# Eps term ahead of raw group 0, Pool's input sum behind the first batch norm, late node-network blocks in two more PSUM banks

### What does this kernel compute?

```python
h = relu(layernorm(x))                                  # x: (3125, 256), 53125 edges sorted by dst
agg = segment_sum(edge_weight[:, None] * h[src], dst)   # layer 0
y = agg + eps_weight * h
z = relu(batchnorm(y @ w1.T))
y = relu(batchnorm((z @ w2.T) * deg ** -0.5)) + h
x = x + y
h = relu(layernorm(x))                                  # layer 1
msg = edge_nn(h[src], W_rel[rel], b_rel[rel])           # twice relu(. @ W.T + b)
agg = segment_sum(msg, dst)
i, f, g, o = split(agg @ W_ih.T + b_ih + b_hh)
hn = sigmoid(o) * tanh(sigmoid(i) * tanh(g))
out = x + (relu(relu(hn @ W1.T + b1) @ W2.T + b2) @ W3.T + b3)
```

### What was edited?

The eps term (transposes, scaled copies, VectorE's wait for them) moves ahead of the branch and of raw group 0. VectorE then adds group 0 and normalises raw group 1 at the head of `layer0`. Pool's 16-share sum gets a wait for `s_bn[0]`, the scales of the first batch norm. In layer 1, the three small layers and the write come at later ticks after the gates (5, 8, 11, 12 where it was 4, 6, 8, 9). From the eleventh block on (`LATE_Q`) they use PSUM banks 6 and 2, which the dense rounds have left, and a block's gates wait only for the gate activations of the block before.

```diff
-       (8, 248), (9, 273), (14, 283), (15, 293), (10, 303), (11, 313))
-GATES, LAYER1, LAYER2, LAYER3, WRITE = 0, 4, 6, 8, 9
+       (8, 248), (9, 273), (14, 280), (15, 288), (10, 300), (11, 312))
+LAYER1, LAYER2, LAYER3, WRITE = 5, 8, 11, 12
+LATE_Q = 10
+        def mlp_banks(q):
+            return (6, 2) if q >= LATE_Q else (3, 4)
...
             pool.wait_ge(s_xr, 16 * NB)
+            pool.wait_ge(s_bn[0], 1)
             for n in range(RUNS):
...
-            def eps_term():
-
-                pe.wait_ge(s_h0, T)
-                for t in range(T):
...
+            pe.wait_ge(s_h0, T)
+            for t in range(T):
...
-                    if k == CH - 1 and ordered:
-                        eps_term()
...
-                if q:
+                if q > LATE_Q:
+                    pe.wait_ge(ms["gact"], q)
+                elif q:
                     pe.wait_ge(ms["a2"], q)
                     pe.wait_ge(ms["out"], q)
+                if q == LATE_Q:
+                    pe.wait_ge(d_ev, ROUNDS * WR)
...
                 pe.wait_ge(ms["a2"], q + 1)
+                if q > LATE_Q:
+                    pe.wait_ge(ms["out"], q)
...
-            normal_raw(0)
             act.wait_ge(s_par, 16)
             for t in range(T):
                 act.wait_ge(s_tr, t + 1)
...
+            normal_raw(0)
             normal_raw(1)
...
                 bases = {}
+                if ordered:
+                    dve.wait_ge(s_h0t, T)
+                    add(0, 0, 0, 0)
+                    normalise_raw(1)
+                    one_hots(1, ed[:, 1, 2, :].bitcast(F32), ew[:, 1, :], 0, True)
...
-                        if ordered and g == 0:
-                            dve.wait_ge(s_h0t, T)
-                        if ordered:
+                        if ordered and g:
                             add(g % 2, g // 2, g, 0, WR * sum(t <= k for t in ADD0))
-                        if ordered and g == 0:
-                            normalise_raw(1)
-                            one_hots(1, ed[:, 1, 2, :].bitcast(F32), ew[:, 1, :], 0, True)
...
             def mlp_gates(q):
                 w = rows_of(q)[1]
                 act.wait_ge(ms["gmm"], q + 1)
+                if q > LATE_Q:
+                    act.wait_ge(ms["hn"], q)
...
                 dve.wait_ge(ms["tc"], q + 1)
+                if q > LATE_Q:
+                    dve.wait_ge(ms["w1"], q)
```

More of the change, by code:

```diff
@@ L80 @@
 MLP = ((0, 40), (1, 66), (2, 92), (3, 118), (4, 144), (12, 157), (5, 170), (6, 196), (13, 209), (7, 222),
-       (8, 248), (9, 273), (14, 283), (15, 293), (10, 303), (11, 313))
-GATES, LAYER1, LAYER2, LAYER3, WRITE = 0, 4, 6, 8, 9
+       (8, 248), (9, 273), (14, 280), (15, 288), (10, 300), (11, 312))
+LAYER1, LAYER2, LAYER3, WRITE = 5, 8, 11, 12
+LATE_Q = 10
 MLP_AT = {tick: q for q, (_, tick) in enumerate(MLP)}
+assert MLP[LATE_Q][1] > max(BUILD_AT) + 10
 END = TICKS + 20
@@ L538, in _ @@
             eps_banks = (3, 4, 6, 7)
-            def eps_term():
-                pe.wait_ge(s_h0, T)
-                for t in range(T):
[L544 to L549, removed]
+            pe.wait_ge(s_h0, T)
+            for t in range(T):
+                if t >= len(eps_banks):
+                    pe.wait_ge(s_h0t, t - len(eps_banks) + 1)
+                for h in range(2):
+                    last = pe.transpose(ps[:, eps_banks[t % 4], h * P:(h + 1) * P], h0[:, t, h * P:(h + 1) * P],
+                                        ident)
+                last.then_inc(s_tr, 1)
             free_at_first(pe, s_y[0], s_y[1], s_l2a)
@@ L805, in mlp1 @@
                 for i in range(2):
-                    last = pe.matmul(ps[:, 3, 0:w], m1[:, i, :], cc[:, 2, i, 0:w], start=(i == 0), stop=(i == 1),
+                    last = pe.matmul(ps[:, mlp_banks(q)[0], 0:w], m1[:, i, :], cc[:, 2, i, 0:w], start=(i == 0), stop=(i == 1),
                                      skip_group_check=True)
@@ L812, in mlp2 @@
                 pe.wait_ge(ms["a1"], q + 1)
-                pe.matmul(ps[:, 3, BLK:BLK + w], m2, mm1[:, 0:w], start=True, stop=True,
+                pe.matmul(ps[:, mlp_banks(q)[0], BLK:BLK + w], m2, mm1[:, 0:w], start=True, stop=True,
                           skip_group_check=True).then_inc(ms["w2"], 1)
@@ L818, in mlp3 @@
                 pe.wait_ge(ms["a2"], q + 1)
+                if q > LATE_Q:
+                    pe.wait_ge(ms["out"], q)
                 for a, (row, k) in enumerate(pieces(w)):
-                    last = pe.matmul(ps[0:k, 4, a * D:(a + 1) * D], mm2[:, row:row + k], m3, start=True, stop=True,
+                    last = pe.matmul(ps[0:k, mlp_banks(q)[1], a * D:(a + 1) * D], mm2[:, row:row + k], m3, start=True, stop=True,
                                      skip_group_check=True)
@@ L1084, in mlp_relu @@
                 act.wait_ge(ms[done[0]], q + 1)
-                act.activation(to[:, 0:w], ps[:, 3, bank_at:bank_at + w], ACT.Relu, bias=col(name)
+                act.activation(to[:, 0:w], ps[:, mlp_banks(q)[0], bank_at:bank_at + w], ACT.Relu, bias=col(name)
                                ).then_inc(ms[done[1]], 1)
@@ L1586, in mlp_out @@
                 for a, (_, k) in enumerate(pieces(w)):
-                    last = dve.tensor_tensor(ost[0:k, a, :], ps[0:k, 4, a * D:(a + 1) * D], b3[0:k, :], ALU.add)
+                    last = dve.tensor_tensor(ost[0:k, a, :], ps[0:k, mlp_banks(q)[1], a * D:(a + 1) * D], b3[0:k, :], ALU.add)
                 own.mark(last)
```

### What did one profiled run look like?

One profiled execution on the slowest core, in us unless ns is written; L12 is line 12 of the kernel. 1 busy time (PEld: TensorE's weight loads), 2 busy tenths in 40 slices (PEclk: granted clock), 3 DMA queues, 4 the chain that ended last, 5 costly groups with the idle time before them and its releaser, 6 DMA issues.

```text
span 1027.2 us, 18669 instructions
## 1 busy us (share of the span) xinstructions
PE 863.7 (84%) x6120; PEld 782.9 (76%) x6120; DVE 627.7 (61%) x1978; ACT 513.7 (50%) x1270; POOL 642.1 (63%) x648
## 2 busy tenths in 40 slices
PE   0768999999898898485999589889999899999785
PEld 0557898897797697485999369878987898799773
DVE  7478768768767754466544565665576565656232
ACT  7558757757766753053675254244334434533121
POOL 6747777777777777700010477777777777777730
PEclk9989999999999998786999899999999999999897
DMA  9523333333333337200224447835764685376420
GB/s 332 156 64 101 104 103 104 106 106 103 105 103 103 104 103 232 110 0 26 78 90 140 145 133 212 239 106 165 244 187 114 177 255 170 111 241 209 121 83 25
DMA packets 84702, 138.91 MB, mean 135 GB/s; under 512 B 12950, under 2 KB 64256, under 8 KB 84480
## 3 DMA queue, kind: packets, MB, share of 16 engines
q0 software_dynamic: 29952, 81.83, 27.3%
q1 hardware_dynamic: 54240, 55.72, 17.1%
q10 hardware_dynamic: 416, 0.17, 0.1%
HBM read 121.36 MB, written 16.31 MB: 134 GB/s over the span
## 4 chain that ended last, share of the span: by engine, by line
PE 40%; POOL 25%; DVE 11%; issue 11%; ACT 9%; DMA 3%; DVEq 1%; POOLq 0%; ACTq 0%; SPq 0%
POOL msg L511 25%; PE ps L778 7%; PE ps L797 7%; PE ps L571 5%; PE ps L573 4%; PE ps L733 4%; PE ps L710 4%; PE ps L761 3%; ACT h0t L1073 2%; ACT sel_t L1058 2%; PE ps L806 1%; PE ps L820 1%; PE ps L672 1%; DVE nodes L1565 1%; DMA msg<-message_table,ed 1%
## 5 line engine op out<-in xcount | busy, mean ns | idle before, releaser
L511 POOL DMA_INDIRECT msg<-message_table,ed x312 | 316.9, 1016 | 130.4 <-issue 93.3
L511 POOL DMA_INDIRECT msg<-ln_table,ed x286 | 278.3, 973 | 97.3 <-issue 84.7
L571 PE MATMUL ps<-oh,msg 128*128 128x128 f32 x1248 | 259.9, 290 | 56.7 <-DMA msg<-ln_table,ed 23.4
L571 PEld LDWEIGHTS ps<-oh,msg 128*128 128x128 f32 x1248 | 201.8, 195 | 74.6 <-issue 36.7
L573 PE MATMUL ps<-oh,msg 128*128 128x128 f32 x1248 | 246.4, 280 | 0.0
L573 PEld LDWEIGHTS ps<-oh,msg 128*128 128x128 f32 x1248 | 194.3, 196 | 0.0
L902 ACT ACTIVATE oh<-ohb,ew 128x128 f32<-128x128 bf16 x286 | 104.1, 389 | 24.3 <-DVE ohb L1191 23.9
L778 PE MATMUL ps<-sel_t,mhi 128*128 128x256 f32 x400 | 107.9, 303 | 6.0 <-DVE mlo L1548 5.8
L1067 ACT ACTIVATE mhi<-h0t 128x512 fp32r<-128x512 f32 x100 | 63.3, 633 | 97.9 <-PE ps L778 93.4
L778 PE MATMUL ps<-sel_t,mlo 128*128 128x256 f32 x400 | 99.4, 282 | 0.0
L1548 DVE TENSOR_TENSOR mlo<-h0t,mhi 128x512 fp32r<-128x512 f32 x100 | 69.2, 692 | 48.0 <-ACT mhi L1067 45.7
(11 more groups left out here) (160 smaller groups left out, 1764.3 us busy)
## 6 DMA issues: line engine op xcount, KB each, us to landing
h0t<-message_table SPq DMA_DIRECT2D x100, 256.0 KB, 3.8
xh<-in_x SPq DMA_DIRECT2D x10, 640.0 KB, 8.6
message_table<-h SPq DMA_DIRECT2D x8, 640.0 KB, 4.1
msg<-message_table,ed POOLq DMA_INDIRECT x312, 3.3
msg<-ln_table,ed POOLq DMA_INDIRECT x286, 2.8
layer_out<-xh SPq DMA_DIRECT2D x5, 640.0 KB, 5.6
h0t<-layer_out SPq DMA_DIRECT2D x15, 200.0 KB
out<-h0t SPq DMA_DIRECT2D x15, 200.0 KB
```

Source lines behind the costliest of these rows:

```text
L511: pool.indirect_dma_start(msg[:, k, :], None, table, bass.IndirectOffsetOnAxis(ap=ed[:, g, layer, c:c + 1], axis=0)).then_inc(s_slot[k], 16)
L571: pe.matmul(ps[:, h, 0:P], msg[:, k, 0:P], oh[:, k, :], start=(c == 0), stop=(c == CH - 1), skip_group_check=True)
```

### How long did it take before?

| | |
|---|---|
| median of 3 runs | 1026.0 us |
| the profiled execution | 1029.14 us, span 1027.2 us |
| busy: TensorE, weight loads | 863.7 us (84%), 782.9 us (76%) |
| busy: VectorE, ScalarE, Pool | 627.7 us, 513.7 us, 642.1 us |
| chain that ended last | PE 40%, POOL 25%, DVE 11%, issue 11%, ACT 9%, DMA 3% |
| gathers, layer 0 (L511, 286) | 278.3 us busy, 973 ns each; idle before them 97.3 us, of it issue 84.7 us |
| gathers, layer 1 (L511, 312) | 316.9 us busy, 1016 ns each; idle before them 130.4 us, of it issue 93.3 us |

### What happened to the run time?

New time over old: 0.9925, so faster.

The changed kernel took 1019.51 us (median of 8 runs, 1015.71 to 1022.12) where the kernel before took 1025.97 us. The ratio is 0.9925 [0.9904, 0.9945]: faster by 0.75%, 7.7 us of 1026, about half of the 16 us that were forecast.

A forecast was written before the change was run, and what follows sets the result against it. The prediction took Pool's gather rate to bound the start and layer 0, and the node network, block after block, the tail. Its sum was 1026 - 10 - 5 + 12 - 13 = 1010 us, range 998 to 1018 us.

The forecast's parts named there:

- Start: Before layer 0: eps copies moved ahead ready raw group 1 about 10 us sooner, removing Pool's idle time: minus 10 us.
- The freed VectorE operation: End of layer 0: the 128x200 operation, held 5.08 us by Pool's sum, falls to a fraction of a microsecond: minus 5 us.
- VectorE held by the moved sum: First batch norm: Pool's 16 shares hold the relation-weight split until they end, stopping the second linear layer: plus 12 us.
- Tail: End of layer 1: gates waiting only for earlier activations let the last gates begin about 995 us: minus 13 us.
- The middle blocks: Layer 1: wider spacing stalls middle blocks for 5 us, named only in the slower case, not in the sum.
- the strongest way to end on the other side: Whole kernel: split held 16 us, middle stalled 5, tail gains 3, start 5: 1034 us; slower by over 0.5%, chance 0.02.

The follow-up runs named there:

- the first four experiments: Changed kernel with eps term put back (0.9955), Pool's wait taken out (0.9958), layer 1's node network put back (0.9917), first ten blocks at old distances (0.9853).
- the last two: Changed kernel with the relation-weight split in two halves (1020.98 us), and with the eps term for only the first 12 of 25 node tiles (1013.95 us).

### Why was the prediction wrong?

The kernel became faster, as forecast, but by 0.75% (7.7 us) instead of 16 us, and 1019.5 us lies above the range of 998 to 1018 us. The main cause is in the node network of layer 1: the late overlap gains about 6.6 us, not 13, and the wider distances that came with it take about as much from the middle blocks. With the distances put back for the first ten blocks alone the kernel took 1011.55 us (ratio 0.9853 [0.9831, 0.9875] against 0.9925 for the change as made), and with the whole node network put back 1018.64 us (0.9917), so the part nets nothing that can be measured. The forecast came as near as it did by luck: its sum of 1010 us holds 12 us for a VectorE held by Pool's moved sum, which did not happen. Without that term the sum is 998 us, 21.5 us below what was measured; the error of 12 us hid part of those on the start and the tail.

The differences below are between ratios to the kernel before, and each carries an uncertainty of 3 to 4 us.

- **Start, forecast minus 10 us, measured about minus 3.** The eps copies were to move ahead of raw group 0. It was right that Pool's idle time of 10.48 us ahead of group 3 of layer 0 would nearly vanish (1.09 us after), and wrong that this is the gain. I took the copies to fit into time in which ScalarE only waited. ScalarE was idle for 6.3 us there; the 25 copies took 9.67 us (25.74 to 35.41 us), so raw group 0's scaling moved from 31.46 to 36.12 us, its first product from 32.63 to 39.22 us, and the Pool gathers that need its slots from 38.71 to 43.79 us, where Pool now stands idle for 5.37 us. Raw group 1's statistics moved from 53.91 to 49.72 us only. With the eps term put back the kernel was 0.30% slower; with half of it left out raw group 0 was on time again at 31.46 us and the kernel took 1013.95 us (ratio 0.9856 against 0.9925).
- **The freed VectorE operation, forecast minus 5 us, measured about minus 3.4.** The mechanism was right: the 128x200 operation fell from 5.08 to 0.26 us. With Pool's wait taken out it took 3.28 us, ending 0.12 us behind Pool's sum, and the kernel was 0.33% slower. In both kernels that run the sum early it ends with the sum, so its price varies with where it falls in it.
- **VectorE held by the moved sum, forecast plus 12 us, measured near 0.** This step failed. From one row in which an operation was held to the end of the sum I inferred that any would be. The subtraction of the relation weights took 1.93 instead of 1.23 us. With the split done in two halves, so that a copy of one SBUF operand fell in the midst of Pool's shares, that copy took 1.25 instead of 0.42 us, and the kernel 1020.98 us (ratio 0.9911, no slower than the change as made). TensorE's second linear layer saw nothing of it: from the scales of the first batch norm to the second batch norm, which came at 456.08 instead of 465.41 us, it took 27.3 us after and 27.8 us before. The Trainium skill, "SBUF — State Buffer", section "Who interferes with whom", says that a VectorE instruction with two SBUF inputs contends with a GpSimd instruction that reads SBUF, over a port pair that one of them has to itself, and, of VectorE's modes that use both ports, that whoever issues first keeps the pair for the whole instruction. The 0.70 us here, below one share of 1.04 us (their median), fit a wait for one instruction. In the 5.08 us of the 128x200 operation before some five shares went by, so there the hold lasted over several instructions, and the measurement decides.
- **Tail, forecast minus 13 us, measured minus 6.6 by itself and 0 net.** This step failed too, and it is the one that cost most. The prediction laid the 21.6 us between the last gather and the last block's gates to each block's wait for the output of the one before, and let the gates begin some 8 us behind that gather; it named TensorE's queue as a bound and put nothing to it. But of those 21.6 us TensorE waited for 5.0 only, by the trace of before:

```profile
PE ps L806 <- DVE h0t L1576: 2.5, 2, 1.7
PE ps L797 <- DVE h0t L1591: 1.9, 1, 1.9
PE ps L797 <- issue: 0.6, 1, 0.6
```

  After the change the distance was 21.7 us. TensorE had not caught up: from the thirteenth block's gates to the last it was busy nearly all the time, and the last groups' products, the gates and the small layers share one queue in a fixed order. The windows after, between the gates of blocks 12, 13, 14, 15 and 16 and to the end (length, then busy time and instructions of TensorE, its weight loads, VectorE, ScalarE and Pool, then the granted clock, the DMA share and GB/s):

```profile
945.45:959.37 13.92, 9.97 (x64) 9.78 (x65) 5.02 (x23) 2.98 (x8) 10.56 (x12) 0.94 0.37 104
959.37:971.00 11.63, 10.60 (x67) 10.23 (x67) 3.86 (x12) 3.30 (x9) 8.00 (x9) 0.93 0.35 103
971.00:982.33 11.33, 10.68 (x89) 10.02 (x87) 5.52 (x21) 3.11 (x10) 3.40 (x4) 1.00 0.38 109
982.33:996.03 13.70, 11.80 (x83) 11.12 (x83) 2.24 (x5) 3.41 (x9) 0.00 (x0) 1.00 0.10 27
996.03:1015.00 18.97, 8.64 (x34) 6.23 (x34) 4.00 (x10) 3.41 (x9) 0.00 (x0) 0.75 0.12 33
```

  TensorE is busy for 33.1 of the 36.7 us between the gates of blocks 13 and 16, and Pool has nothing left to do from 975.3 us on. What the overlap could win was TensorE's waiting alone. Those waits, after, from 945 to 996 us (total, times, longest):

```profile
PE ps L810 <- DVE h0t L1586: 5.3, 2, 3.9
PE ps L801 <- issue: 1.9, 2, 1.3
PE ps L826 <- ACT h0t L1093: 1.0, 1, 1.0
PE ps L801 <- DVE nodes L1234: 0.6, 1, 0.6
```

  and before, from 950 to 1008.7 us:

```profile
PE ps L806 <- DVE h0t L1576: 8.8, 4, 4.7
PE ps L797 <- issue: 3.1, 3, 1.2
PE ps L797 <- DVE h0t L1591: 1.9, 1, 1.9
PE ps L797 <- DVE nodes L1226: 1.5, 1, 1.5
```

  They sum to 8.8 us after and 15.3 us before: 6.5 us saved, near the 6.6 us of the runs. The longest that is left stands ahead of the first small layer of block 12, which waits for its own block's gates and products on ScalarE and VectorE:

```profile
957.32 1.40 PE L810 MATMUL ps<-h0t,late_sb 128*128 128x200 f32 x4 [3.95 <-DVE h0t L1586]
```

- **The middle blocks, not in the sum.** That the wider distances stall middle blocks was named only as part of the strongest way to end on the other side, with 5 us, and stood at nothing in the sum; it cost 7.4 us (1011.55 us with the old distances for the first ten blocks). The write moved from 9 to 12 ticks behind the gates, and some middle blocks follow each other by 13, so that their gates, which up to the eleventh block still wait for the output of the block before, had one tick of slack instead of four. TensorE's wait ahead of the gates rose from 0.9 to 6.4 us in that stretch, and was 0.9 us again with the old distances.

Undone one at a time, the three parts account for 3.1, 3.4 and minus 0.8 us, 5.7 of the 7.7 us; the difference is within the intervals.

### What carries over to other kernels?

A schedule in ticks has a slack for each wait: when the distance between the stages of a block grows, compare it with the smallest distance between two blocks that still wait for each other, and lengthen it only for those that do not. Before pricing an overlap at the end, add up what the busiest in-order queue still has to do; only its waiting can be won. Work that is moved into an engine's idle time has to be held against the length of that time, and an idle time that vanishes further on is no gain if the work in front of it moved back.

### What did the runs show of the hardware?

- A VectorE operation that fell into Pool's running 16-share sum was held in two ways. In place 128x200 max with a constant, when the sum ran early: 5.08 and 3.28 us, where it takes 0.26 us with the sum elsewhere, ending 0.12 us after the sum in both. In the sum's first shares: a 128x1024 subtraction held for 0.70 us and a 128x512 copy for 0.83 us, and Pool's sum took 17.2 instead of 15.8 us. No run here tells what makes the difference.
- Behind the moved eps term TensorE stood for 4.78 us ahead of raw group 0's first product, and for 4.28 us with half the term, when the first scaled chunk had been ready for over 2 us (the scaling starts at 36.12 and 31.46 us, a chunk takes 0.5 us, the products start at 39.22 and 34.37 us). In both kernels its branch on the flag comes there; before the change the branch lay in idle time. The branch is the likely cause and was not tried by itself. The Trainium skill, "Runtime: NRT & Kernel Launch", section "Instruction fetch mechanics", states that a taken branch to a page outside the current window has to wait for a fetch; no row here shows the fetch.
- Single launches vary: the kernel before from 1022.49 to 1029.39 us in the 19 runs beside the first four experiments (median 1026.5 us), with a median of 1030.1 us beside the last two. A difference of 3 us is within that spread and can be told only from the ratio to the kernel before on the same chip, over several runs.
